# A two-layer kernel whose four engines' step orders are written as strings of letters in place of a timetable

## The chip, the cores and the metric

The kernel runs on one core of one Trainium2 chip. The metric is the device time of one execution in microseconds (us). Five engines work side by side, each in the order of its own program: TensorE (PE; its weight loads are shown as PEld), VectorE (DVE), ScalarE (ACT), GpSimd (POOL) and SyncE (SP), which here issues DMAs. They wait for each other by semaphores.

## What is computed

Two transformer layers on two batches (1024 tokens, 128 channels, float32). Both layers are modulated by a small vector; layer 0 has a second-order Taylor attention and a top-2 mixture of eight experts, layer 1 an attention in which only the 34 queries of largest norm per head are computed, and a top-1 mixture of eight matrices.

```python
h = layernorm(x) * (1 + ca) + sa
x = x + ga * taylor_attention(h)                       # stages A, B
h = layernorm(x) * (1 + cb) + sb
x = x + gb * experts_top2(h)                           # stages C (router), D (experts)
h = layernorm(x) * (1 + ca1) + sa1
x = x + ga1 * attention_of_top_queries(h)              # stages E, F (search), G
h = layernorm(x) * (1 + cb1) + sb1
x = x + gb1 * expert_top1(h)                           # stages H (router), I (experts)
```

## The kernel before

All weights and x stay in SBUF. The work is cut into nine stages, A to I, each once per batch. For every engine a stage is a Python generator (`stage_a` to `stage_i` in each engine's block); between two `yield`s stands a **step**, some instructions with their waits. A step is named here by its stage, a small letter for batch 0 and a capital for batch 1, and its number from 0, as "DVE c5"; step 0 is what stands before the first `yield`, often nothing. Each engine runs the steps of up to three stages interleaved, and the order in which the program is written down is the order in which the engine issues: a step that waits holds up all behind it on its engine.

In the old kernel the order comes from the class `Timetable` (L95 to L151): `TIMES` gives planned times at marks of each stage, every `yield` a place in its stage, `BEHIND` an offset per engine and `BEFORE` which stage must follow which. `lead` orders PE (delaying a step whose PSUM bank or input is planned to be busy), `follow` the other engines. Nothing of it is computed on the chip.

PSUM has eight banks, used as rings: two for transposes (T), two for products (M), one each for sums (U), gate, up and down. `take` gives out a bank on PE and waits until its last readers have freed it; `ready` and `freed` are the readers' side, `moved` waits until a product has been copied away.

The steps that matter here:

- Stage A, per tile t of 128 tokens: PE projects q, k, v (L475), ACT scales them into `ext` (L904 to L908, "heads"), DVE multiplies pairs into `feat` (two steps per tile, L1308 to L1311), PE adds to the state (L492, L497) and transposes the features (L422), ACT copies them back (L920). `feat` has two buffers. DVE A0 is the norm's statistics (L1267), A3 the root-mean-square scale (L1295 to L1297), which ACT's first heads wait for.
- Stage B: PE B1 to B3 attention products, B4 and B6 transposes of them (and a product), B5 and B8 transposes of the result, B7 and B9 output projection; DVE b5 and b6 add the residuals (L1330).
- Stages C and H: norm (DVE steps 0 to 2: statistics, variance, normalising) and router (DVE steps 3 to 8; step 4 the maximum, 5 after ACT's exponential, 7 the search for the indices, L1381, 8 the weights). PE's router products have eight columns (L576).
- Stage D, 16 expert steps per batch: PE step n has gate and up of expert step n-2 (L604) and down of n-4 (L614), ACT step n the gelu and the shifted up of n-1 (L993 to L1003), DVE step n the products of n-2 (L1410 to L1428).
- Stage E: norm, projections (PE, L645, L651), norms of the queries (DVE e7). Stage F, on DVE alone: fourteen searches in the query norms (L1463 to L1475). Stage G: PE g3 to g10 gather the chosen queries with masks that DVE g2 to g9 make (L1496), g11 to g21 scores and transposes of probabilities, g23 a transpose (L756), g24 the way back to tokens, g25 and g26 the output projection; DVE g24 and g25 are its residuals; ACT does penalties (L1045), exponentials (L1051) and copies (L1059).
- Stage I, 16 masked steps: DVE masks the input (L1608), PE multiplies (L821).

POOL scales weights of layer 1 in stage F (L1171) and adds a bias to x (L1187). SP loads the inputs, takes the routing weights through DRAM to all partitions (`wb`), and stores the result.

Of the kernel before, what the change touches and what calls it, by code (L numbers as in the profile page):

```python
# [13 lines left out]
P = 128  # L14
B, N, D = 2, 1024, 128
# [49 lines left out]
TIMES = {("A", 0): (0.33, 19.0, 30.85, 49.8, 51.45), ("B", 0): (46.64, 53.32, 60.34),  # L65
# [8 lines left out]


BEHIND = {("ACT", "A", 0): -2.87, ("DVE", "A", 0): -5.89, ("ACT", "B", 0): -0.54, ("DVE", "B", 0): -2.4, ("ACT", "C", 0): 0.0,
# [7 lines left out]

BEFORE = {(name, b): [(chr(ord(name) - 1), b)] if name > "A" else [] for name, b in TIMES}

BEFORE["D", 1] += [("D", 0)]
BEFORE["E", 0] += [("B", 1)]  # L90
BEFORE["F", 1] += [("F", 0)]
BEFORE["G", 1] += [("G", 0)]


class Timetable:  # L95

    def __init__(self):
        self.late = {key: [] for key in TIMES}
        self.now = None
        self.bank_free = {}
        self.done_by = {}

    def clock(self, key, at):
        marks = TIMES[key]
        place = at * (len(marks) - 1)
        n = min(int(place), len(marks) - 2)  # L110
        return marks[n] + (place - n) * (marks[n + 1] - marks[n]) + sum(delay for start, delay in self.late[key] if start <= at)

    def follow(self, engine, stages):
        agenda = [[self.clock(key, 0.0) + BEHIND.get((engine, *key), 0.0), n, stages[key[0]](key[1]), key]
                  for n, key in enumerate(TIMES) if key[0] in stages]
        waiting = {key: list(before) for key, before in BEFORE.items()}
        while agenda:
            entry = min(agenda, key=lambda a: a[:2])
            open_stages = [e for e in agenda if e[3] in waiting.get(entry[3], ())]
            if open_stages:  # L120
                entry[0] = min(e[0] for e in open_stages) + 0.01
                continue
            waiting.pop(entry[3], None)
            at = next(entry[2], None)
            if at is None:
                agenda.remove(entry)
            else:
                entry[0] = self.clock(entry[3], at) + BEHIND.get((engine, *entry[3]), 0.0)

    def lead(self, stages, next_banks):  # L130
        agenda = [[self.clock(key, 0.0), n, stages[key[0]](key[1]), key, 0.0, "", ()] for n, key in enumerate(TIMES)]
        waiting = {key: list(before) for key, before in BEFORE.items()}
        while agenda:
            entry = min(agenda, key=lambda a: a[:2])
            time, _, steps, key, at, banks, readers = entry
            free = [self.bank_free.get(bank, time) for bank in next_banks(banks)]
            free += [self.done_by.get(product, time + 1.0) for product in readers]
            if at == 0.0:
                open_stages = [e[3] for e in agenda]
                free += [time + 1.0 if other in open_stages else self.clock(other, 1.0) for other in waiting[key]]  # L140
            if max(free, default=time) > time:
                delay = max(free) - time + 0.01
                self.late[key].append((at, delay))
                entry[0] = time + delay
                continue
            self.now = key
            step = next(steps, None)
            if step is None:
                agenda.remove(entry)
                continue  # L150
            at, banks, readers = step if isinstance(step, tuple) else (step, "", ())  # L151
            entry[0], entry[4:] = self.clock(key, at), [at, banks, readers]


def adaln_two_layers(nc, a, out):
    with ExitStack() as ctx:
# [198 lines left out]
        plan = Timetable()  # L355
# [8 lines left out]
        RING_OF = {"T": "T", "M": "M", "U": "U", "g": "gate", "u": "up", "d": "down"}  # L364

        def next_banks(letters):

            return [RING[RING_OF[c]][(turn[RING_OF[c]] + letters[:i].count(c)) % len(RING[RING_OF[c]])]
                    for i, c in enumerate(letters)]

        def take(ring, key, until, readers=1):
# [44 lines left out]
        def _(pe):  # L416
            mm = nc.tensor.matmul

            def transposes(srcs, key, until, rows=P):
                ps = take("T", key, until)  # L420
# [32 lines left out]
            def stage_a(b):  # L453
                yield 0.05, "T", ()
                if b == 0:
                    pe.wait_ge(consts, N_IDENT)
                norm(0, b, 0, 0.06)
                yield 0.1, "T", ()
                norm(0, b, 1, 0.11)
                if b == 0:  # L460
                    yield 0.13, "gu", ()
                    gates(0)
                yield 0.2, "M", ()

                pe.wait_ge(sq_ready, (b + 1) * NBLK)
                ps = take("M", ("ss", b), 0.21)
# [1238 lines left out]
```

## Time and profile before

| | us |
|---|---|
| timed runs, median of 3 | 392.55 (390.93 to 394.7) |
| the profiled execution | 390.99 |
| its span | 389.0 |
| TensorE's mean granted clock | 0.908 of full speed |

| engine | busy us of the span | share |
|---|---|---|
| PE | 322.8 | 83% |
| DVE | 262.6 | 68% |
| ACT | 201.3 | 52% |
| POOL | 22.6 | 6% |

A line of the timeline gives the start, the duration, the engine, the line of the kernel, the operation, what it writes and reads, the shape and the count; in brackets the time that the engine had been idle before it and what it waited for. A line with a count merges neighbours of one kind.

### The profile page before, as it was taken

The page shows a single profiled execution, that of the slowest core. Times are in us where ns is not written, and L with a number is a line of the kernel's source. Part 1 is how long each engine was busy: PE and PEld are TensorE (multiplying, and loading weights), DVE is VectorE, ACT ScalarE, POOL GpSimd, SP SyncE. Part 2 cuts the span into 40 slices and gives each one's busy share as a digit, 9 for nine tenths or more (in the row PEclk, how much of TensorE's full clock was granted, in tenths as well). Part 3 has the DMA queues.
Part 4 walks back from the last instruction along what each step waited for, and adds up shares of the span by engine and source line. Part 5 has one row for each costly group of instructions (what it writes and reads, how often), then busy time and mean ns, then how long its engine had stood idle before and what let it go on. Part 6 is the DMA issues. An engine that isn't in the chain of part 4 may idle for free. (4 is left out here: it accounts for less than half of the span.)

```text
span 389.0 us, 6554 instructions
## 1 busy us (share of the span) xinstructions
PE 322.8 (83%) x2467; PEld 220.3 (57%) x2467; DVE 262.6 (68%) x731; ACT 201.3 (52%) x362; POOL 22.6 (6%) x46
## 2 busy tenths in 40 slices
PE   5768868687999999958797799886937689979996
PEld 5646534465656546746463474655524536857895
DVE  3857834675867636685799986665699777555664
ACT  2458836378585434455674458996216327326000
POOL 8000000000000000002900000002000000000000
PEclk9959999979699999985999899999976589999899
DMA  8730000000042202000311221000000000000101
GB/s 253 155 82 2 3 0 2 0 2 2 3 145 75 108 8 102 0 3 3 109 54 56 78 87 54 2 0 3 0 0 2 0 3 0 2 2 27 29 1 56
DMA packets 15735, 14.66 MB, mean 38 GB/s; under 512 B 4757, under 2 KB 13401, under 8 KB 15705
## 3 DMA queue, kind: packets, MB, share of 16 engines
q1 hardware_dynamic: 14840, 13.20, 11.0%
q10 hardware_dynamic: 864, 1.05, 0.9%
q8 instruction: 20, 0.33, 0.4%
q14 instruction: 11, 0.08, 0.1%
HBM read 13.13 MB, written 1.11 MB: 37 GB/s over the span
## 5 line engine op out<-in xcount | busy, mean ns | idle before, releaser
L604 PE MATMUL psum<-hT,gup 128*128 128x512 f32 x128 | 63.5, 620 | 0.0
L614 PEld LDWEIGHTS psum<-downg,act_sb 128*128 128x128 f32 x256 | 33.5, 194 | 21.0 <-issue 11.3
L614 PE MATMUL psum<-downg,act_sb 128*128 128x128 f32 x256 | 34.7, 280 | 5.5 <-DVE act_sb L1428 5.3
L993 ACT ACTIVATE t_sb<-psum,gub 128x512 f32<-128x512 f32 x32 | 22.0, 687 | 31.0 <-PE psum L604 20.6
L821 PE MATMUL psum<-ewg,hm 128*128 128x128 f32 x256 | 34.5, 290 | 2.3 <-DVE hm L1608 2.2
L821 PEld LDWEIGHTS psum<-ewg,hm 128*128 128x128 f32 x256 | 32.2, 200 | 7.2 <-DVE hm L1608 3.7
L604 PEld LDWEIGHTS psum<-hT,gup 128*128 128x128 f32 x128 | 23.0, 199 | 20.5 <-issue 18.6
L920 ACT ACTIVATE featT<-psum 128x512 f32<-128x512 f32 (+1 forms) x48 | 23.7, 525 | 15.8 <-PE psum L422 15.2
L1608 DVE SCALAR_TENSOR_TENSOR hm<-psum,hT 128x512 f32<-128x512 f32 x32 | 21.8, 689 | 12.7 <-PE psum L821 11.1
L422 PE MATMUL psum<-ident,feat 128*128 128x128 f32 x160 | 27.3, 310 | 1.8 <-ACT featT L920 1.8
L1410 DVE SCALAR_TENSOR_TENSOR t_sb<-t_sb,wb 128x512 f32<-128x512 f32 x32 | 21.9, 683 | 7.2 <-ACT t_sb L993 4.4
L422 PE MATMUL psum<-ident,xn 128*128 128x128 f32 x64 | 12.6, 343 | 16.1 <-issue 7.8
L422 PEld LDWEIGHTS psum<-ident,feat 128*128 128x128 f32 x160 | 19.6, 156 | 5.7 <-ACT featT L920 4.7
L492 PE MATMUL psum<-feat,v 128*32 128x128 f32 x256 | 12.6, 325 | 10.3 <-DVE feat L1311 10.2
L1330 DVE TENSOR_TENSOR x_sb<-x_sb,psum 128x512 f32<-128x512 f32 x16 | 10.8, 681 | 15.2 <-PE psum L614 6.7
L422 PEld LDWEIGHTS psum<-ident,xn 128*128 128x128 f32 x64 | 9.2, 176 | 19.1 <-issue 13.5
L1309 DVE TENSOR_TENSOR feat<-ext 128x1024 f32<-128x1024 f32 x16 | 19.5, 1218 | 0.0
L1311 DVE TENSOR_TENSOR feat<-ext 128x1024 f32<-128x1024 f32 x16 | 19.5, 1217 | 0.0
L492 PEld LDWEIGHTS psum<-feat,v 128*32 128x32 f32 x256 | 7.2, 126 | 21.1 <-DVE feat L1311 17.0
L1051 ACT ACTIVATE srow<-srow,rowst 128x1024 f32<-128x1024 f32 (+1 forms) x10 | 11.4, 1143 | 9.4 <-DVE rowst L1527 9.4
L475 PE MATMUL psum<-wqkv,hT 128*128 128x384 f32 x32 | 15.9, 590 | 0.2 <-DVE x_sb L1330 0.2
L858 ACT ACTIVATE xn<-x_sb,sd 128x128 f32<-128x128 f32 x32 | 13.2, 485 | 4.1 <-DVE sd L1278 4.1
(215 smaller groups left out, 605.4 us busy)
## 6 DMA issues: line engine op xcount, KB each, us to landing
wb<-w_rows SPq DMA_DIRECT2D x16, 512.0 KB, 3.6
x_sb<-in_L_attn_x_dram SPq DMA_DIRECT2D x4, 256.0 KB, 5.8
gup<-_L_ffn_gate_up_proj_dram SPq DMA_DIRECT2D x1, 1024.0 KB, 6.3
out_dram<-x_sb SPq DMA_DIRECT2D x4, 256.0 KB, 2.4
featT<-in_L_wmod_dram ACTq DMA_DIRECT2D x2, 384.0 KB, 3.5
downg<-in_L_ffn_down_proj_dram SPq DMA_DIRECT2D x1, 512.0 KB
ewg<-in_L_ffn_expert_W_dram SPq DMA_DIRECT2D x1, 512.0 KB
wqkv<-in_L_attn_w_kv_dram ACTq DMA_DIRECT2D x1, 128.0 KB, 4.9
```

The source lines that it names most:

```text
L422: last = nc.tensor.transpose(ps[0:rows, i * P:(i + 1) * P], src, ident[:, :])
L475: filled(mm(ps[:, 0:3 * D], hT[:, cols(b, t)], wqkv[:, :], start=True, stop=True), ("qkv", b, t))
L492: mm(sums[Q * i:Q * (i + 1), r * STW:r * STW + P], v0[:, g % NF, h, :], f[:, H0 + h], start=(t == 0 and r == 0), stop=(t == TB - 1), skip_ ...
L604: filled(mm(ps, gup[:, e, c:c + I], hT[:, bcols(b, k)], start=True, stop=True), key)
L614: last = mm(sums[k][:, t * P:(t + 1) * P], act_sb[:, i % 2, t * P:(t + 1) * P], downg[:, b, e, :], start=False, stop=(e == E - 1), skip_gr ...
L821: last = mm(sums[k][:, t * P:(t + 1) * P], hm[:, i % 2, t * P:(t + 1) * P], ewg[:, b, e, :], start=False, stop=(e == E - 1), skip_group_ch ...
L920: freed(fn(featT[:, t, c:c + w, :].rearrange("p c w -> p (c w)"), ps[:, 0:w * P], ACT.Copy), ("featT", b, t, n))
L993: freed(fn(t_sb[:, i % 2, :], ready(act, key), ACT.Gelu_apprx_sigmoid, bias=gub[:, 0, e:e + 1]), key)
L1309: v.tensor_tensor(f[:, 0:HALF // 2], own[:, 0:HALF // 2], rolled[:, 0:HALF // 2], ALU.mult)
L1311: v.tensor_tensor(f[:, HALF // 2:HALF], own[:, HALF // 2:], rolled[:, HALF // 2:], ALU.mult)\
L1410: v.scalar_tensor_tensor(out=t, in0=t, scalar=GLU_LIMIT, in1=wb[:, group % WSLOTS, e % 2, :], op0=ALU.min, op1=ALU.mult).then_inc(moe_tw, 1)
L1608: ins = v.scalar_tensor_tensor(out=hm[:, i % 2, :], in0=ps, scalar=float(e), in1=hT[:, bcols(b, k)], op0=ALU.is_equal, op1=ALU.mult)
```

## The change

The timetable goes: `TIMES`, `BEHIND`, `BEFORE` and `Timetable` with `clock`, `follow` and `lead`, and in `take` the two lines that fed it. Every `yield` loses its place in time, every helper the argument for it. Instead `ORDER` holds one string per engine, and a new `follow` takes one step of the stage and batch that each letter names. The instructions of a step, its waits, the buffers and the banks' rings are not edited. (A stage's last letter also ends its generator; some letters are empty steps.)

```diff
-TIMES = {("A", 0): (0.33, 19.0, 30.85, 49.8, 51.45), ("B", 0): (46.64, 53.32, 60.34),
...
-class Timetable:
...
+ORDER = {
+    "PE": ("aaaaaaaaaaaaaaaaaaaaaaabbAbbbAbAbbbAbcAAAAcAAcAAcAAAAcddAAddAAdAdAddBBddBdBdBBddBBdBdBddddCeCCCe"
+           "eeeCDDeeDeeDeeDDDDfDfDDgDgDgggggggggDggDggDDggggDgDgDEggEEEEEgEEEEEggFgFhhhGhhhGGGGGGGGGGGGGGGGG"
+           "hGiGiGiGiiGiGiGGiGiHiiHHiHHiHiiiiiHIIIIIIIIIIIIIIIIII"),
+    "ACT": ("aaaaaaaaaaaaaaaaaaaaaaaaaaaaaAaaaaabbAAbbbAbAbAAcAAAcAcAcAAAcAAAcAAAAAAcAdAdAAAdAdAAddAdBddBdBdB"
+           "BddBdBddCdeCCCCeeCeeCDDDeeeDgDDDDDDDgDggDgDgDgDggDggDgEgggEEEEEEEghhhGhhhhGGhGGGGGGhGGGGGGHHHHHHHH"
+           "H"),
+    "DVE": ("aaaaaaaaaaAaaaaaaaaaaabAAbbbbbAbAAccAAcAAAAcccAAccAcAAdAdAAdddAdddBdddBBddBBBdddBdCCddCdeeeCCCC"
+           "CCeeeeDDDeDfffDfDfffffDffDfffDfgDDgggDggggggDggDggggDggDgDgDggDDEEEgEEEgEEFFFFFgFghFhFFhFFFFFFGh"
+           "GGGGGhGGhGGGhGGGGhGhGiGGGGiiGiiGiGiiGiGHHiHiiiiHHiHiHiHHIiIIIIIIIIIIIIIIIII"),
+    "POOL": ("ffFF"),
+}
+def follow(engine, stages):
+    running = {}
+    for c in ORDER[engine]:
+        if c not in running:
+            running[c] = stages[c.upper()](int(c.isupper()))
+        next(running[c], None)
+    assert all(next(steps, None) is None for steps in running.values())
...
-            if plan.now:
-                plan.bank_free[bank] = plan.done_by[key] = plan.clock(plan.now, until)
...
-                yield 0.05, "T", ()
+                yield
...
-            plan.lead(dict(A=stage_a, B=stage_b, C=stage_c, D=stage_d, E=stage_e, F=stage_f, G=stage_g, H=stage_h,
-                           I=stage_i), next_banks)
+            follow("PE", dict(A=stage_a, B=stage_b, C=stage_c, D=stage_d, E=stage_e, F=stage_f, G=stage_g, H=stage_h,
+                           I=stage_i))
```

The old order, worked out from the timetable and written in the same letters:

```
"PE": ("aaaaaaaaaaaaaaaaaaaaaaabbbbAbAbAbbbAbAAAAccAAcAAcAAAAcAddAddAAdAdAdddddBBBdBBdBdBdBBdBddddCeCCCe"
       "eeeCDDDeeeDeeeDffDDDDDDDggDgggggggggDggDggDggDggDgDgDgEgEEEEEEEEEEgFFggghhhhhhGGGGGGGGGGGGGGGGGG"
       "hGGiiiGiGiGiGiGiGiGiHiHHiHHiHiiiiiHIIIIIIIIIIIIIIIIII"),
"ACT": ("aaaaaaaaaaaaaaaaaaaaaaaaaaaaaaaaaabbbAAbAbAbAbAAAAAccAcAcAAAcAAAAcAAAAAcAdAdAAdAAdAAdAddddBdBBdB"
       "BddBdBdddCCCCeCeeCeeCDDDeeeDDDDDDDDgDggDggDgDgggDgDggggEEEEEEEEghhhhhhhGhGGGGGGGGhGGGGGGHHHHHHHH"
       "H"),
"DVE": ("aaaaaaaaaaaaaaaaaaaaaabAAAbbbbbbAAAAcAccAAAAccAAccAcAcAAddAAddAdddddBddBdBddBBdBBddddCCCdeeeCCCC"
       "CCeDDeeeDeDfffDfffDffDfffDfffDfDDggDgggggggggDggDggDggDggDgDggDDEEEgEEEEEgFFFFFggFhhFhFFFFFFFFhG"
       "GhGGGGGGhGGGhGGGhGGhGGGGiiGGiiiGiGiiiGGHHiHiiiHiHiHiHiHHiIIIIIIIIIIIIIIIIII"),
"POOL": ("ffFF"),
```

Leaving out empty steps, the order differs at 12 places on PE, 8 on ACT, 28 on DVE and nowhere on POOL. Those that the prediction comes to:

| engine | old order | new order |
|---|---|---|
| DVE | a10 ... a21 A0 | A0 a10 ... a21 |
| DVE | b6 A3 | A3 b6 |
| DVE | A6 c0 A7 c1 | c0 c1 A6 A7 |
| DVE | A12 A13 c5; A14 c7; A15 c8 | c5 A12 A13; c7 A14; c8 A15 |
| ACT | A18 c5 | c5 A18 |
| PE | d8 d9 d10 B1 B2; d11 B3; d12 B5; d14 B7 | B1 d8 d9 B2 d10; B3 d11; B5 d12; B7 d14 |
| DVE | d11 B2; d13 B3 B4 d14 B5; B6 d15 | B2 d11; B3 B4 B5 d13 d14; d15 B6 |
| DVE | d17 C0 C1 | C0 C1 d17 |
| PE | D2 e5 e6; D3 e8 | e5 e6 D2; e8 D3 |
| DVE | f4 f5 D5; D6 f8 | D5 f4 f5; f8 D6 |
| PE | g15 g16 D16 | D16 g15 g16 |
| ACT | g8 D15 | D15 g8 |
| PE | E6 E7 E8 E9 E10 g23 | g23 E6 E7 E8 E9 E10 |
| DVE | h1 F6; h2 F7 F8 | F6 h1; F7 F8 h2 |
| DVE | h4 G2 G3 G4 G5; h7 G14 | G2 G3 G4 G5 h4; G14 h7 |
| PE | i2 G20; i3 G21; i7 G25; i8 G26 | G20 i2; G21 i3; G25 i7; G26 i8 |
| DVE | i1 G20; G21 i2; i8 G24 | G20 i1; i2 G21; G24 i8 |

## Rows read from the trace of the kernel before

**Rows 1.** The page's first part: busy us of each engine, its share, instructions.

```profile
PE 322.8 (83%) x2467; PEld 220.3 (57%) x2467; DVE 262.6 (68%) x731; ACT 201.3 (52%) x362; POOL 22.6 (6%) x46
```

**Rows 2.** Stretches: bounds, length; busy PE, PEld, DVE, ACT, POOL; PEclk; DMA share; GB/s.

```profile
73.00:105.00 32.00, 24.46 (x286) 18.20 (x286) 24.76 (x82) 21.55 (x54) 0.00 (x0) 0.79 0.01 1
...
105.00:166.00 61.00, 60.90 (x360) 36.68 (x361) 36.33 (x70) 33.52 (x56) 0.00 (x0) 1.00 0.21 70
...
196.00:226.00 30.00, 24.75 (x109) 15.22 (x107) 28.19 (x43) 16.36 (x24) 0.00 (x0) 0.94 0.18 68
```

**Rows 3.** The timeline of batch 0's feature loop around tile 3, and DVE A0.

```profile
32.19 0.29 DVE L1308 TENSOR_TENSOR feat<-ext 128x128 f32<-128x128 f32 x1 [0.58 <-ACT ext L905]
...
33.54 1.22 DVE L1311 TENSOR_TENSOR feat<-ext 128x1024 f32<-128x1024 f32 x1
...
35.61 0.64 PE L492 MATMUL psum<-feat,v 128*32 128x128 f32 x16
...
52.97 1.64 DVE L1267 BATCH_NORM_STATS2 stats<-x_sb 128x6 f32<-128x128 f32 x8
```

**Rows 4.** The timeline at the start of batch 1's feature loop.

```profile
71.17 0.18 ACT L893 ACTIVATE rms<-psum 128x8 f32<-128x8 f32 x1 [1.08 <-PE psum L468]
...
71.97 0.81 PE L475 MATMUL psum<-wqkv,hT 128*128 128x384 f32 x2
...
72.17 0.69 DVE L1330 TENSOR_TENSOR x_sb<-x_sb,psum 128x512 f32<-128x512 f32 x1 [2.85 <-PE psum L549]
...
73.60 0.47 ACT L904 ACTIVATE ext<-psum,rms 128x256 f32<-128x256 f32 x1 [2.26 <-DVE rms L1297]
...
76.99 1.08 PE L492 MATMUL psum<-feat,v 128*32 128x128 f32 x16 [3.10 <-DVE feat L1311]
...
81.98 1.08 PE L492 MATMUL psum<-feat,v 128*32 128x128 f32 x16
```

**Rows 5.** The timeline where the router of batch 0 meets that loop; last, the searches.

```profile
94.67 0.23 DVE L1366 TENSOR_TENSOR lg<-lg,lred 128x64 f32<-128x64 f32 x1
...
94.82 1.28 ACT L966 ACT_TABLE_LOAD   x1
...
97.42 1.08 PE L492 MATMUL psum<-feat,v 128*32 128x128 f32 x16 [2.39 <-DVE feat L1311]
...
102.41 1.08 PE L492 MATMUL psum<-feat,v 128*32 128x128 f32 x16
...
363.71 1.11 DVE topi L1381 x8
```

**Rows 6.** The timeline at the second norm of batch 1 and its router.

```profile
170.90 1.62 PE L422 MATMUL psum<-ident,xn 128*128 128x128 f32 x8 [2.98 <-DVE xn L1281]
...
173.44 3.55 PE L576 MATMUL psum<-wr,hT 128*128 128x8 f32 x16 [0.92 <-issue]
```

**Rows 7.** The timeline where PE waits for layer 1's first large exponential.

```profile
249.23 1.09 PE L422 MATMUL psum<-ident,srow 128*128 128x128 f32 x8 [1.33 <-ACT srow L1051]
```

**Rows 8.** The timeline: the transpose g23, and the router of batch 0 in layer 1.

```profile
279.40 0.27 PE L756 MATMUL psum<-ident,om 128*128 128x128 f32 x1
...
299.25 1.92 PE L576 MATMUL psum<-w,yT 64*128 64x8 f32 x16 [0.82 <-ACT yT L1112]
```

**Rows 9.** The timeline before the gather of batch 1.

```profile
307.21 0.23 DVE L1366 TENSOR_TENSOR lg<-lg,lred 128x64 f32<-128x64 f32 x1
...
308.00 4.17 PE L683 MATMUL psum<-marks,qv 128*32 128x128 f32 x128 [1.33 <-DVE marks L1496]
```

**Rows 10.** The timeline where layer 1's attention of batch 1 ends.

```profile
346.09 0.69 DVE L1330 TENSOR_TENSOR x_sb<-x_sb,psum 128x512 f32<-128x512 f32 x1 [1.10 <-PE psum L777]
...
350.05 1.16 PE L821 MATMUL psum<-ewg,hm 128*128 128x128 f32 x8 [2.24 <-DVE hm L1608]
```

**Rows 11.** The timeline of POOL's and DVE's products at 190 us.

```profile
189.66 2.75 POOL L1171 TENSOR_TENSOR ewg<-ewg,gate 128x1024 f32<-128x1024 f32 x1
...
190.30 2.66 DVE L1428 SCALAR_TENSOR_TENSOR act_sb<-u_sb,t_sb 128x512 f32<-128x512 f32 x1
```

More of the change, by code:

```diff
@@ L61 @@
 NQ = P // Q
-TIMES = {("A", 0): (0.33, 19.0, 30.85, 49.8, 51.45), ("B", 0): (46.64, 53.32, 60.34),
[8 rows of a table removed]
-BEHIND = {("ACT", "A", 0): -2.87, ("DVE", "A", 0): -5.89, ("ACT", "B", 0): -0.54, ("DVE", "B", 0): -2.4, ("ACT", "C", 0): 0.0,
[7 rows of a table removed]
[L87 to L92, printed above, removed]
-class Timetable:
[L101 to L152, printed above, removed]
@@ L362, in adaln_two_layers, with take @@
         uses, frees = [0] * 8, [0] * 8
[L364 to L371, printed above, removed]
+        def take(ring, key, readers=1):
             bank = RING[ring][turn[ring] % len(RING[ring])]
@@ L417, in _, with transposes @@
             mm = nc.tensor.matmul
-            def transposes(srcs, key, until, rows=P):
-                ps = take("T", key, until)
+            def transposes(srcs, key, rows=P):
+                ps = take("T", key)
                 for i, src in enumerate(srcs):
@@ L423, in transposes, with norm @@
                 filled(last, key)
-            def norm(i, b, k, until):
+            def norm(i, b, k):
                 pe.wait_ge(ln_xn[i][k], (b + 1) * TPB)
-                transposes([xn[:, b, k * TPB + t, :] for t in range(TPB)], ("ln", i, b, k), until)
+                transposes([xn[:, b, k * TPB + t, :] for t in range(TPB)], ("ln", i, b, k))
             def setup():
@@ L542, in turn_out @@
                         moved(pe, ("back", b, k, n))
-                    transposes([at[:, k * TPB + t, :] for t in range(TPB)], ("atT", b, k), (0.7, 0.9)[k])
+                    transposes([at[:, k * TPB + t, :] for t in range(TPB)], ("atT", b, k))
                 def project(k):
                     moved(pe, ("atT", b, k))
-                    ps = take("M", ("wo0", b, k), (0.8, 0.98)[k])
+                    ps = take("M", ("wo0", b, k))
                     for t in range(TPB):
@@ L602, in up @@
                         key = (ring, b, k, e)
-                        ps = take(ring, key, (i + 0.3) / (len(steps) + 2))
+                        ps = take(ring, key)
                         filled(mm(ps, gup[:, e, c:c + I], hT[:, bcols(b, k)], start=True, stop=True), key)
@@ L607, in down_step @@
                     if e == 0:
-                        sums[k] = take("down", ("moe", b, k), (i + E + 2.5) / (len(steps) + 2))
+                        sums[k] = take("down", ("moe", b, k))
                         moved(pe, ("wT", 0, b))
@@ L624, in stage_d @@
                 for i in range(len(steps) + 2):
-                    yield (i + 0.1) / (len(steps) + 2), ("gu" if i < len(steps) else "") + ("d" if i >= 2 and steps[i - 2][1] == 0 else ""), \
-                        [("wT", 0, b)] if i >= 2 and steps[i - 2][1] == 0 else ()
+                    yield
                     if i < len(steps):
@@ L648, in stage_e @@
                 for k in range(NBLK):
-                    yield 0.72 + 0.1 * k, "M", ()
-                    ps = take("M", ("kT", b, k), 0.75 + 0.1 * k)
+                    yield
+                    ps = take("M", ("kT", b, k))
                     filled(mm(ps, wk1[:, :], hT[:, bcols(b, k)], start=True, stop=True), ("kT", b, k))
-                yield 0.9, "TT", [("idxcol", b - 1)] if b else ()
+                yield
                 pe.wait_ge(qn_ready, b + 1)
                 for k in range(NBLK):
-                    transposes([qn[:, b, k * TPB + t, :] for t in range(TPB)], ("qnT", b, k), 0.95, rows=H1)
+                    transposes([qn[:, b, k * TPB + t, :] for t in range(TPB)], ("qnT", b, k), rows=H1)
             def stage_f(b):
-                yield 0.0
+                yield
             def stage_g(b):
-                yield 0.001, "MMU", ()
+                yield
                 pe.wait_ge(idx_ready, b + 1)
@@ L706, in turn_probs @@
                     if c == CHUNKS:
-                        ps = take("T", ("probx", b), until)
+                        ps = take("T", ("probx", b))
                         for t in range(TB):
@@ L804, in spread @@
                     key, ring = ("expert", b, k), ("gate", "up")[k]
-                    ps = take(ring, key, 0.5 * (k + 1))
+                    ps = take(ring, key)
                     for j in range(NQ):
@@ L810, in start_sum @@
                 def start_sum(k):
-                    sums[k] = take(("down", "gate")[k], ("ffn", b, k), 0.5 * (k + 1) + 0.05)
+                    sums[k] = take(("down", "gate")[k], ("ffn", b, k))
                     mm(sums[k], wT[:, b, k, :], ebg[:, b].rearrange("p t d -> p (t d)"),
@@ L1260, in folds, with norm @@
                 freed(ins, ("gates", 0))
-            def norm(i, b, at, step):
+            def norm(i, b):
                 for t in range(TB):
@@ L1284, in stage_a @@
             def stage_a(b):
-                yield from norm(0, b, 0.0, 0.03)
+                yield from norm(0, b)
                 if b == 0:
@@ L1377, in route @@
                 n = mark(ins)
-                yield at + 4 * step
+                yield
                 dve.wait_ge(dve_step, n)
@@ L1382, in route @@
                 n = mark(ins)
[L1383 removed]
+                yield
                 dve.wait_ge(dve_step, n)
@@ L1397, in stage_c @@
             def stage_c(b):
-                yield from norm(1, b, 0.02, 0.06)
-                yield from route(0, b, rb[:, :], TOPK, 0.4, 0.1)
+                yield from norm(1, b)
+                yield from route(0, b, rb[:, :], TOPK)
             def stage_d(b):
@@ L1442, in stage_e @@
             def stage_e(b):
-                yield from norm(2, b, 0.02, 0.06)
+                yield from norm(2, b)
                 dve.wait_ge(w1_in, 16 * DMAS_W1)
                 for t in range(0, TB, 2):
-                    yield 0.33 + 0.4 * t / TB
+                    yield
                     ps = ready(dve, ("qv", b, t))
```

381 lines of the change are left out of this document (190 added, 191 removed), and 15 rows, old and new, of tables (BEHIND, TIMES).

## Prediction

> **What bounds the kernel now.** I read the page's first part, then the stretches, then the timeline around every place where a step changes sides. TensorE (PE) is busy 322.8 of 389.0 us, VectorE (DVE) 262.6 [rows 1]; no engine is the bound everywhere. From 105 to 166 us PE is busy 60.90 of 61.00 us: there a new order can gain nothing unless it shortens PE's work, and it loses only where it opens a hole. From 196 to 226 us it is DVE, 28.19 of 30 us. From 73 to 105 us neither is full (PE 24.46, DVE 24.76 of 32): a loop through ScalarE (ACT), DVE and PE sets the pace, and the granted clock is 0.79 on average [rows 2]. So a moved step is worth something only where an engine stands still for it. I put each of the 48 moves beside the timeline and asked what its engine waited for there, and who waits for the step that is now second.
>
> **What the change cannot touch.** Every engine issues the same instructions; only steps change places. No moved step issues a DMA: ACT's six loads stand in its setup and SP's queue is not written by letters. GpSimd (POOL) keeps "ffFF". PSUM banks rotate within rings, and no moved PE step passes another one of its own ring, so each keeps its bank. On ACT the moved steps pass exponentials, square roots and gelus only with Copy, Identity, Square or Relu, so the order of the functions that call for a table, and with it the count of loads, stays.
>
> **Part by part.**
>
> *DVE A0 early (+0.2).* The eight statistics of batch 1 take 1.64 us [rows 3]. They stood behind DVE a21, where DVE had nothing else to do, and now stand inside batch 0's feature loop, ahead of a10. DVE had 0.58 us of idle time there [rows 3], so the feature of tile 3, ready at 33.54 + 1.22 = 34.76 us, comes 1.64 - 0.58 = 1.06 us later, at 35.82. PE used it at 35.61 [rows 3]: 0.2 us late. Bounds: 0 if the next wait absorbs it, 1.06 if it travels whole; I take 0.2, the lateness at the reader.
>
> *DVE A3 ahead of b6 (-0.8).* A3 turns the root that ACT finished at 71.17 + 0.18 = 71.35 into the scale that ACT's first heads wait for. It was queued behind the residual b6, which began only at 72.17; the heads began at 73.60 after 2.26 us of waiting, and PE stood still 3.10 us before 76.99 [rows 4]. With A3 first, the scale is there at about 72.0; then the projection, ending 71.97 + 0.81 = 72.78, ends last. The heads start 0.8 us earlier, and so does all of the chain behind them. The cover for b6 is the same gap: its consumer is the next batch-0 statistics. These (c0, c1, some 2.5 us) now run before the products of tile 1; feature 0 is there at 76.2, the statistics end at 78.7 and the products 2.5 us later, at 81.2, where PE's state products, at 81.98 in the old run [rows 4], would begin 0.8 earlier as well: it costs nothing, but has nothing to spare. Bounds: 0 to -0.8.
>
> *DVE c5, c7, c8 ahead of the feature products (+1.3).* c5 needs the router's exponential. In the old order DVE ran the products of tile 4 from 94.81 while ACT loaded the table (94.82, 1.28 us) and took the exponential behind it [rows 5]. In the new one c5 stands at the head of DVE's queue, and behind it wait both products of tile 4, and for those PE, which is already idle 2.39 us before 97.42. ACT now takes c5 before its copy A18; the load stood ahead of its wait in the old run (94.82, before the maximum's subtraction, 94.67 + 0.23, had ended), so ACT can load during DVE's part and the exponential can be there by 95.2 rather than at some 96.4 (94.82 + 1.28 and the exponential itself). Then c5 costs the products about 0.9 us. Further on c7 (1.11 us, as the eight searches in [rows 5]) and c8 (five operations some 0.22 us apart, 1.1 us) each pass one product of tile 5: feature 5 is later by 1.5 us, where PE has 0.2 us to spare (its step began at 102.41 on the projection's end). ACT's earlier heads and PE's idle time before its next copy take back about 0.2. The loop's end is later by 0.9 + 0.4 = 1.3 us. Bounds: 0 if the products hide behind PE's half-clock projections; 2.6 if ACT loads only after the maximum (another 1.3). I take 1.3: the row shows the load ahead of its wait.
>
> *PE's attention steps among the expert steps, 125 to 160 us (0).* B1 moves two expert steps up, B3, B5 and B7 one. PE is full there and its sum is the same. The cover is the two PSUM-to-SBUF engines: with PE's step durations kept, ACT's turned copies and DVE's B1 to B5 still end before PE asks, the closest by 0.3 us. If that cover goes, an expert step waits.
>
> *DVE C0, C1 ahead of d17 (-0.3).* The statistics of batch 1's second norm no longer wait for the last product. ACT's root and DVE's wait for it are then covered by d17, and PE's transposes, which waited 2.98 us until 170.90 [rows 6], start about 0.3 us earlier: not more, since d17's 2 us now stand between the root and its reader.
>
> *185 to 265 us (0).* From 196 to 226 DVE is full, so moving D5 and D6 past searches changes no sum. Before 249.23 PE stood 1.33 us for ACT's exponential [rows 7]; D16 now fills that hole. But ACT's D15 goes before g8: its table load (1.28 us, as in [rows 5]) and three activations, some 3.3 us, now precede the copies that free the transpose banks, and PE's g18 meets that wait about 1.3 us later. Gain 1.3, given back 1.3. Bounds: -1.3 to +0.2.
>
> *PE g23 ahead of E6 (+0.2).* A transpose of 0.27 us [rows 8] goes in front of the projections that the top-k search waits for. h2, on DVE, moves behind two searches: PE's h steps come 2.4 us later, ending close to 303.9, just ahead of G1. Its eight-column products took 1.92 us at full clock and 3.55 at half [rows 6, 8]; at half they would end past G1's start by about 1.2. Bounds: 0.2 to 1.4.
>
> *DVE h4 behind G5 (-0.4).* h4's two operations (307.21 and the one before it, 0.4 us) stood between the index copies and the first mask, and PE waited 1.33 us for that mask [rows 9].
>
> *PE G25, G26 ahead of i7, i8; DVE i8 ahead of G25 (-0.9).* In the old order i8 stood ahead of G26, whose residual (346.09) held up the statistics (1.64 us, as in [rows 3]), and behind those the masked input for PE's 350.05, a wait of 2.24 us [rows 10]. G26 ends one masked step earlier, which is worth at most the 1.10 us that DVE waited for it; I take 0.9, as steps overlap (the one at 350.05 lasts 1.16 with its start). DVE's i8 fits into that wait. The rest of the swaps here exchange neighbours of which neither is waited for: 0.
>
> Sum: 0.2 - 0.8 + 1.3 - 0.3 + 0.2 - 0.4 - 0.9 = -0.7 us. The profiled execution took 390.99 us, its span 389.0 and 2.0 around it; so 390.3 for one like it. The three timed runs have a median of 392.55; the four executions together one of 391.8, and from that I take 391.1.
>
> **A lock that could move.** The product step at 190.30 took 2.66 us where its kind takes 0.69, while POOL multiplied expert weights from 189.66 to 192.41 [rows 11]; the keys' reduction behind it then set the search's start. The Trainium skill ("SBUF — State Buffer", "SBUF: two separate sides") says that a VectorE operation with two SBUF inputs and a GpSimd operation reading SBUF exclude each other, the later one waiting for the whole of the first. By that rule the row would be 192.41 plus the operation itself, about 193.1; the trace has 192.96, so it agrees. In the sum the collision stays, since the weights' arrival that starts this product moves as little as POOL's.
>
> **Rivals.** *Gains without the price:* if the c steps hide in the half-clock stretch (-1.3), the fill at 248 stays (-1.3) and PE's transposes, no longer preceded by 3 us of idle time, leave the clock up for the router's products (3.55 to 1.92, -1.6), the time is 391.1 - 4.2 = 386.9. For it: the loop's clock is only 0.79; against it: three things have to hold. *Slower, by one wait:* DVE's queue head in the loop. If ACT's load runs only after the maximum (+1.3) and c7 and c8 pass to PE in full (+2.2 less the 0.4 counted), it is 391.1 + 1.3 + 1.8 = 394.2; it decides once feature 5 comes later than PE's projection, 102.4 us. A further tile at half clock then adds to it. *Nothing moves:* every moved step was covered; 391.8. *The lock is met elsewhere:* the product at 190.30 starts before or after POOL's operation, -2.0, so 389.1; it takes a product 0.7 us earlier against POOL, or 2.1 later.
>
> **Numbers.** About 1% is what a measurement of this kernel tells from no change: here 388.6 and 396.5. Forecast 0.40; nothing moves 0.12; the lock 0.08; gains without the price 0.25; slower 0.15. All of the first three lie within 1%; of the faster rival I count its 0.25 and 0.02 of the lock as beyond 1%, of the slower one 0.12. So faster 0.27, same 0.61, slower 0.12. The range runs from the faster rival, 386.9, to the slower rival with the late router products added, 394.2 + 1.2 = 395.4.
>
> **What would show it.** A3's scale before 72.1 us and PE's wait before 77 us down to 2.3; tile 4's feature at about 98 us, and PE's step on tile 5 later than its projection; no hole in PE from 106 to 166; PE's wait for the masked input at 350 down to 1.3 or less; no hole at 248 but one near 253. Wrong it would be if a step in the full stretches waits, if the granted clock of the loop (0.79, [rows 2]) is another, or if the exponential at 95 comes after 96.

## The result, and the profile after

The changed kernel takes 394.62 us (median of 22 runs, 392.5 to 397.59), the kernel before 393.06 in as many runs beside it: a ratio of 1.0052, 95% interval [1.0028, 1.0076], so 2.0 us slower. The forecast was 391.1, some 0.7 us faster than its own base. The time lies in the range and within 1%, but on the other side. Ratios, here and below, leave out executions more than 1.5% longer than the kernel's fastest, so one need not equal that of the medians beside it; the profiles of e2, e7 and e11 below are of such longer executions.

The profiled execution took 394.46 us, its span is 392.5. The line numbers are 77 to 79 lower than before, as the timetable is gone. The first part of the page after, which answers to [rows 1]:

```profile
PE 326.5 (83%) x2467; PEld 219.9 (56%) x2467; DVE 262.0 (67%) x731; ACT 200.3 (51%) x362; POOL 22.5 (6%) x46
```

The counts are the same; PE is busy 3.7 us longer with the same 2467 instructions. Stretches of the kernel after (columns as in [rows 2]), then the one row of the kernel before that did not stand there:

```profile
73.00:105.00 32.00, 24.05 (x276) 18.08 (x274) 23.18 (x81) 20.09 (x50) 0.00 (x0) 0.85 0.00 1
105.00:166.00 61.00, 60.06 (x384) 36.00 (x384) 36.92 (x69) 33.10 (x58) 0.00 (x0) 1.00 0.21 70
196.00:226.00 30.00, 24.49 (x103) 14.56 (x102) 28.01 (x42) 16.36 (x25) 0.00 (x0) 0.94 0.19 66
...
304.00:350.00 46.00, 42.84 (x397) 29.80 (x398) 28.10 (x101) 20.20 (x30) 0.00 (x0) 0.78 0.01 2
```

```profile
304.00:350.00 46.00, 40.84 (x403) 29.37 (x403) 30.13 (x117) 19.02 (x30) 0.00 (x0) 0.88 0.01 1
```

From 304 to 350 us the granted clock is 0.78 on average instead of 0.88, and PE is busy 2.0 us longer. That is batch 1's gather and scores. (Two other stretches differ as much, 2.1 us before 54 us and 1.9 behind 350; the bounds cut the two orders at different work.) The chain of waits there, kernel after (start, duration, engine, what, line):

```profile
308.22 0.06 DVE farcol L1409
308.28 0.02 issue
308.31 2.19 ACT srow L966 x2
310.51 1.28 ACT L887
311.81 0.27 ACT lg L887
312.07 0.02 issue
312.10 0.23 DVE lred L1290
...
312.47 0.46 DVE marks L1417
...
312.98 1.30 PE psum L604 x28
```

and the same place before:

```profile
307.06 0.14 DVE lred L1365
307.19 0.02 issue
307.21 0.23 DVE lg L1366
307.44 0.43 DVE marks L1496
307.87 0.14 issue
308.00 4.24 PE psum L683 x104
```

Before, the chain goes from the masks straight into the gather. After, it leaves DVE for ACT's key maps, a table load of 1.28 us and the router's exponential, and only then comes back to the masks and to PE. In the timeline of the kernel after:

```profile
308.27 1.72 DVE L1417 TENSOR_SCALAR marks<-idx_bc,tok_id 128x544 fp32r<-128x544 f32 x4
308.31 2.19 ACT L966 ACTIVATE srow<-iota_key,farcol 32x1024 f32<-32x1024 f32 x2 [4.46 <-DVE farcol L1409]
...
308.90 3.39 PE L604 MATMUL psum<-marks,qv 128*32 128x128 f32 x96 [0.95 <-DVE marks L1417]
...
310.51 1.28 ACT L887 ACT_TABLE_LOAD   x1
311.81 0.26 ACT L887 ACTIVATE lg<-lg 128x64 f32<-128x64 f32 x1
...
312.10 0.22 DVE L1290 TENSOR_REDUCE lred<-lg 128x8 f32<-128x64 f32 x1 [0.90 <-ACT lg L887]
...
312.98 1.25 PE L604 MATMUL psum<-marks,qv 128*32 128x128 f32 x32 [0.69 <-DVE marks L1417]
...
315.24 3.62 PE L618 MATMUL psum<-kT,qselx 128*32 128x512 f32 x4 [1.01 <-DVE qselx L1428]
```

DVE's h5 waits 0.90 us for the exponential; the last masks stand behind it on DVE, and PE's gather, in one piece before [rows 9], has a hole of 0.69 us. The score products behind it take 3.62 us, where the kernel before took 1.90 for the same four. In the timeline of the kernel before, the same load stands eight microseconds ahead of its exponential, while ACT has nothing to do:

```profile
299.17 1.28 ACT L966 ACT_TABLE_LOAD   x1
...
307.47 0.26 ACT L966 ACTIVATE lg<-lg 128x64 f32<-128x64 f32 x1 [7.02 <-DVE lg L1366]
...
313.20 1.90 PE L697 MATMUL psum<-kT,qselx 128*32 128x512 f32 x4 [1.03 <-DVE qselx L1507]
```

### The profile page after: what moved, and what is told of

It is laid out like the page before. It is cut to its first block and busy times, and to the rows that moved or that the text cites. A ratio compares the mean times of both kernels' runs of the same rounds, so it can differ in the third digit from the quotient of the medians.

```text
span 392.5 us, 6554 instructions
## 1 busy us (share of the span) xinstructions
PE 326.5 (83%) x2467; PEld 219.9 (56%) x2467; DVE 262.0 (67%) x731; ACT 200.3 (51%) x362; POOL 22.5 (6%) x46
## 5 line engine op out<-in xcount | busy, mean ns | idle before, releaser
L526 PE MATMUL psum<-hT,gup 128*128 128x512 f32 x128 | 62.1, 608 | 0.0
L526 PEld LDWEIGHTS psum<-hT,gup 128*128 128x128 f32 x128 | 22.5, 195 | 21.4 <-issue 18.7
L742 PE MATMUL psum<-ewg,hm 128*128 128x128 f32 x256 | 32.6, 281 | 1.6 <-DVE hm L1529 1.6
L742 PEld LDWEIGHTS psum<-ewg,hm 128*128 128x128 f32 x256 | 30.4, 191 | 5.4 <-DVE hm L1529 2.8
L415 PE MATMUL psum<-feat,v 128*32 128x128 f32 x256 | 11.6, 305 | 10.5 <-DVE feat L1232 10.3
L345 PEld LDWEIGHTS psum<-ident,xn 128*128 128x128 f32 x64 | 8.9, 171 | 19.7 <-issue 16.1
L1232 DVE TENSOR_TENSOR feat<-ext 128x1024 f32<-128x1024 f32 x16 | 19.5, 1219 | 0.0
L1230 DVE TENSOR_TENSOR feat<-ext 128x1024 f32<-128x1024 f32 x16 | 19.5, 1218 | 0.0
```

The source lines that it names most:

```text
L415: mm(sums[Q * i:Q * (i + 1), r * STW:r * STW + P], v0[:, g % NF, h, :], f[:, H0 + h], start=(t == 0 and r == 0), stop=(t == TB - 1), skip_ ...
L526: filled(mm(ps, gup[:, e, c:c + I], hT[:, bcols(b, k)], start=True, stop=True), key)
L742: last = mm(sums[k][:, t * P:(t + 1) * P], hm[:, i % 2, t * P:(t + 1) * P], ewg[:, b, e, :], start=False, stop=(e == E - 1), skip_group_ch ...
L1230: v.tensor_tensor(f[:, 0:HALF // 2], own[:, 0:HALF // 2], rolled[:, 0:HALF // 2], ALU.mult)
L1232: v.tensor_tensor(f[:, HALF // 2:HALF], own[:, HALF // 2:], rolled[:, HALF // 2:], ALU.mult)\
```

## The experiments

Each stretch below runs from the start of one PE step to that of another, read from the timelines: **A13 to d2** holds the router in the feature loop, **G3 to i1** gather and scores of layer 1's batch 1, **i10 to H1** and **i14 to i17** the end of that attention and the masked steps behind it (where PE falls to 1.2 GHz in some kernels and not in others). One profile each; the ratio is against the kernel before on the same chip.

| kernel | ratio, interval | median us | A13 to d2 | G3 to i1 | i10 to H1 | i14 to i17 |
|---|---|---|---|---|---|---|
| before | | 393.06 | 13.92 | 19.50 | 4.65 | 4.43 |
| after | 1.0052 [1.0028, 1.0076] | 394.62 | 14.74 | 23.81 | 3.76 | 3.28 |
| e1 | 1.0014 [0.9971, 1.0058] | 395.34 | 14.75 | 19.54 | 4.65 | 4.40 |
| e2 | 1.0007 [0.9971, 1.0044] | 394.0 | 13.29 | 23.49 | 3.75 | 3.28 |
| e3 | 0.9989 [0.9958, 1.0021] | 393.08 | 14.74 | 19.73 | 3.75 | 3.27 |
| e4 | 1.0055 [1.0016, 1.0094] | 395.88 | 13.28 | 23.80 | 3.75 | 3.28 |
| e5 | 0.9987 [0.9954, 1.0020] | 391.52 | 14.74 | 19.74 | 3.76 | 3.28 |
| e6 | 1.0028 [0.9990, 1.0066] | 394.12 | 14.74 | 21.76 | 3.76 | 3.28 |
| e7 | 0.9990 [0.9953, 1.0027] | 392.66 | 13.35 | 23.46 | 3.76 | 3.28 |
| e8 | 0.9977 [0.9938, 1.0016] | 391.64 | 13.29 | 19.67 | 3.75 | 3.33 |
| e9 | 0.9954 [0.9906, 1.0002] | 390.93 | 14.74 | 19.74 | 3.75 | 3.28 |
| e10 | 1.0097 [1.0048, 1.0147] | 398.13 | 13.94 | 25.04 | 4.65 | 3.33 |
| e11 | 0.9886 [0.9811, 0.9962] | 390.77 | 13.34 | 19.74 | 3.75 | 3.28 |
| e12 | 0.9865 [0.9803, 0.9927] | 389.19 | 13.73 | 19.75 | 3.75 | 3.27 |

**e1, e2, e4: the order in two halves.** Each engine's string is cut where both orders have issued the same steps.

```diff
-"PE": new, "ACT": new, "DVE": new
+"PE": new[:157] + old[157:], "ACT": new[:152] + old[152:], "DVE": new[:167] + old[167:]
```

> The new order on every engine up to layer 1's value transposes of batch 0 (before 265 us), the old one behind. The waits read from the two traces give this part: A3 ahead of b6 -0.8, the router in the loop +0.7 to +1.3, C0 and C1 ahead of d17 -1.2, D16 and D15 +0.3, another +0.3 at D8. Theory 'the loss is behind 265 us': 0 to -1 us against the kernel before. Theory 'the loss is the router in the feature loop': +1 to +2 us. Theory 'only the granted clock fell otherwise': no difference from the kernel before beyond the interval.

```diff
-"PE": new, "ACT": new, "DVE": new
+"PE": old[:157] + new[157:], "ACT": old[:152] + new[152:], "DVE": old[:167] + new[167:]
```

> The old order up to 265 us, the new one behind: batch 0's norm behind the searches, the exponential h7 behind the key maps, the residual G25 and G26 earlier. Theory 'the loss is behind 265 us': +2 to +3 us against the kernel before, with PE's wait for the second norm of batch 0 10 us instead of 7.5 and its masked products interrupted once for 0.7 us. Theory 'the loss is the router in the loop': -0.5 to +0.5 us (late norm +0.5, mask +0.5, G26 -0.9).

```diff
-"PE": new, "ACT": new, "DVE": new
+"PE": old[:102] + new[102:], "ACT": old[:104] + new[104:], "DVE": old[:83] + new[83:]
```

> The old order up to 166 us (feature loops, mixing, PE's attention steps among the expert steps), the new one behind. Theory 'the loss is behind 265 us': +1 to +2 us against the kernel before, as C0 and C1 take some 1 off and the end adds 2 to 3. Theory 'the loss is the router in the loop': -1 us.

The times of e1 and e2 tell neither half from nothing (intervals 0.7 to 0.9% wide), and e2's misses what was expected of the late loss; e4 is slower, 1.0055. The rows say more: G3 to i1 is 19.5 us with the old rear and 23.5 to 23.8 with the new one, and the rear gives 2 us back at its end (i10 to H1 and i14 to i17), which the expectation for e2 had counted only in part. So the largest loss that the rows show lies behind 265 us, in one stretch; which half the net 2 us come from, these times do not show.

**e3: the whole group undone.** On DVE the late norm and h4, on ACT the exponential h7. ACT's h7 is one of the eight moved steps of ACT; it does not stand in the table above the prediction.

```diff
-DVE  F5 g25; F6 h1; F7 F8 h2; G2 G3 G4 G5 h4
+DVE  g25 F5; h1 F6; h2 F7 F8; h4 G2 G3 G4 G5
-ACT  G1 G2 h7
+ACT  h7 G1 G2
```

> The new order with one group undone: on DVE g25, h1, h2 stand ahead of the searches F5, F6, F7 again and h4 ahead of the masks, on ACT the exponential h7 ahead of the key maps. Theory 'the loss is the late norm and exponential': the whole +2 us against the changed kernel goes, so 0 us or up to -0.9 against the kernel before. Theory 'the loss is elsewhere': +1.5 to +2 us against the kernel before, as the changed kernel.

The loss is gone: 0.9989, and G3 to i1 is back at 19.73.

**e5, e6: its two parts apart.**

```diff
-DVE  G2 G3 G4 G5 h4
+DVE  h4 G2 G3 G4 G5
-ACT  G1 G2 h7
+ACT  h7 G1 G2
```

> The new order with only h4 (DVE) and h7 (ACT) put back: h4 ahead of the first mask, the exponential ahead of the key maps, so its table load stands in ACT's idle time ahead of it. In the changed kernel the stretch from the first gathered tile (G3) to the experts of batch 0 (i1) takes 23.81 us, in the old order 19.5. Theory 'the hole before the last gathered tile keeps TensorE at 1.2 GHz': the hole of 0.7 us goes, the stretch falls to 19.5 to 20.5 us, the time by 3 us against the changed kernel. Theory 'the late norm does it': the stretch falls by the hole alone, to 23 us, and the time by 0.5 us.

```diff
-DVE  F5 g25; F6 h1; F7 F8 h2
+DVE  g25 F5; h1 F6; h2 F7 F8
```

> The new order with only the second norm of batch 0 put back on DVE: g25, h1, h2 ahead of the searches F5, F6, F7. Theory 'the late norm shifts TensorE's level-1.2 stretch into the score products': the stretch G3 to i1 falls from 23.81 to about 20.2 us (0.7 of hole stays), the time by 2.5 to 3 us against the changed kernel. Theory 'the hole does it': the stretch stays at 23 to 24 us; g26 to G3 goes from 21.9 back to 22.5, so the time is that of the changed kernel or 0.6 us more.

With only h4 and h7 put back the stretch is 19.74 us and the ratio 0.9987: this pair is enough. (The two were only moved together, so what each does alone is not shown.) With only the norm put back the hole stays (0.69 us) and the stretch is 21.76, between the two expectations. In this profile the granted clock is 0.50 from 305 to 315 us, 1.00 from 315 to 321, when the scores run (1.90 us), and 0.50 again from 322 to 328: the same hole costs less. That its price depends on where TensorE's level stands when it comes is a reading of this one profile.

**e9: the wait taken from the masks' path.** The exponential and its load stay late; only DVE's h5, which waits for them, goes behind the last mask.

```diff
-DVE  G6 G7 h5 G8 G9
+DVE  G6 G7 G8 G9 h5
```

> The changed kernel with one further step moved: DVE's h5, which waits for the exponential, goes behind the last mask (G9), into the time in which DVE waits for the gathered rows. The exponential and its table load stay late, where the change put them; only the masks no longer stand behind them. Theory 'the hole is what costs': no wait of PE before the last gathered tile, G3 to i1 at 19.3 to 19.8 us instead of 23.8, 3 to 4 us less than the changed kernel (so -1 to -2 against the kernel before). Theory 'the late table load costs in another way' (ACT's key maps and exponentials behind it): G3 to i1 stays above 22 us.

Timeline of e9:

```profile
309.32 4.45 PE L604 MATMUL psum<-marks,qv 128*32 128x128 f32 x128 [0.94 <-DVE marks L1417]
...
310.94 1.28 ACT L887 ACT_TABLE_LOAD   x1
...
312.52 0.22 DVE L1290 TENSOR_REDUCE lred<-lg 128x8 f32<-128x64 f32 x1
...
314.77 1.90 PE L618 MATMUL psum<-kT,qselx 128*32 128x512 f32 x4 [1.00 <-DVE qselx L1428]
```

The load is as late as in the changed kernel, yet the gather is in one piece again (x128), the scores take 1.90 us, the stretch 19.74 and the ratio is 0.9954. So it is the hole that costs, not the load's place.

**e10: the group alone, on the order of before.**

```diff
-DVE  h4 G2 G3 G4 G5
+DVE  G2 G3 G4 G5 h4
-ACT  h7 G1 G2
+ACT  G1 G2 h7
```

> The order of before with that one group alone: h4 behind G5 on DVE, h7 behind G2 on ACT. Theory 'the hole is what costs, and more with the late norm': G3 to i1 goes from 19.5 to 21.7 us as with the late norm put back, the first mask is 0.4 us earlier: +1.5 to +2 us against the kernel before. Theory 'it costs only together with the late norm': G3 to i1 at 20.2 (hole of 0.7 alone), +0.3 us.

1.0097, some 3.8 us, more than expected, from a hole of 0.69. The profiles of before and e10 happen to be alike until the hole. Stretches of before, then of e10 (columns as in [rows 2]):

```profile
54.00:62.00 8.00, 7.49 (x39) 2.49 (x40) 3.40 (x22) 2.95 (x8) 0.00 (x0) 1.00 0.01 2
301.00:307.00 6.00, 2.87 (x14) 2.58 (x13) 4.03 (x14) 0.00 (x0) 0.00 (x0) 0.54 0.00 0
312.00:323.00 11.00, 9.61 (x54) 4.64 (x44) 9.22 (x51) 4.51 (x7) 0.00 (x0) 0.84 0.00 1
323.00:329.00 6.00, 5.75 (x38) 3.67 (x37) 3.92 (x11) 3.90 (x8) 0.00 (x0) 1.00 0.00 0
```

```profile
54.00:62.00 8.00, 7.52 (x40) 2.49 (x40) 3.40 (x22) 2.95 (x8) 0.00 (x0) 1.00 0.00 0
301.00:307.00 6.00, 2.82 (x14) 2.52 (x13) 4.03 (x14) 0.07 (x1) 0.00 (x0) 0.54 0.00 0
312.00:323.00 11.00, 9.99 (x52) 4.09 (x43) 6.72 (x41) 2.66 (x4) 0.00 (x0) 0.50 0.01 2
323.00:329.00 6.00, 6.00 (x27) 4.38 (x28) 4.02 (x14) 3.02 (x6) 0.00 (x0) 0.52 0.00 0
```

Up to 307 us both have the same granted clock. In both it is near its lower level, 1.2 GHz (0.54), when the gather begins. Before, PE gathers for 4.17 us without a break and the stretch behind it has 0.84, then 1.00; in e10 the gather is broken and both stretches behind it stay at 0.50 and 0.52. The scores run at 1.2 GHz, and G3 to i1 takes 25.04 us instead of 19.50. Of those 5.5 us the hole itself is 0.69.

**e7: the router in the loop undone.**

```diff
-DVE  c5 A12 A13; c7 A14; c8 A15
+DVE  A12 A13 c5; A14 c7; A15 c8
-ACT  c5 A18
+ACT  A18 c5
```

> The new order with the router steps put back behind the feature products: c5, c7, c8 on DVE, c5 on ACT. By the waits, A13 to A14 goes from 7.02 to 6.28 us and A14 to d2 from 7.73 to 7.0 to 7.6: the time falls by 0.8 to 1.4 us against the changed kernel. Theory 'the loop hides them (projections at half clock)': no change. G3 to i1 stays at 23.8 us by both.

A13 to d2 falls from 14.74 to 13.35 us, as expected; the ratio is 0.9990, where the changed kernel's is 1.0052. That is 2.4 us, more than the 1.4 of the stretch, and the rest is not placed.

**e8: one move alone, on the order of before.**

```diff
-PE   i7 G25; i8 G26
+PE   G25 i7; G26 i8
-DVE  i8 G24
+DVE  G24 i8
```

> The order of before with one move of the new one alone: PE's G25 and G26 one expert step earlier, DVE's i8 behind G24. Theory 'the end gains in two places': i10 to H1 from 4.65 to 3.75 us (the wait) and i14 to i17 from 4.43 to 3.28 (no stretch at 1.2 GHz there), together -2 us against the kernel before. Theory 'only the wait goes': -0.9 us, i14 to i17 at 4.4.

Both places gain in the profile, 0.90 and 1.10 us; the time, 0.9977, has an interval that holds no change as well as the expected 2 us.

**e11, e12: what gains, kept.**

```diff
-DVE  G2 G3 G4 G5 h4; c5 A12 A13; c7 A14; c8 A15; g15 D14; g17 D15; G20 i1; i2 G21
+DVE  h4 G2 G3 G4 G5; A12 A13 c5; A14 c7; A15 c8; D14 g15; D15 g17; i1 G20; G21 i2
-ACT  G1 G2 h7; c5 A18; D15 g8
+ACT  h7 G1 G2; A18 c5; g8 D15
-PE   D16 g15 g16; G20 i2; G21 i3
+PE   g15 g16 D16; i2 G20; i3 G21
```

> The changed kernel without the groups that lose by the rows: h4/h7, the router ahead of the feature products, D16 ahead of g15 with D15 ahead of g8, and the swaps of G20, G21 with i1 to i3 go back to the old order. Theory 'what is left gains as read': A5 to A13 -1.1, d18 to e4 -0.9 to -1.7, i10 to H1 -0.9, i14 to i17 -1.1, together -3 to -5 us against the kernel before. Theory 'gains in front are given back where TensorE's level falls': -1 to -2 us.

```diff
-DVE  h4 G2 G3 G4 G5 G6 G7 h5 G8 G9
+DVE  G2 G3 G4 G5 h4 G6 G7 G8 G9 h5
-ACT  h7 G1 G2
+ACT  G1 G2 h7
```

> The version that keeps what gains: as the kernel e11_kept, but h4 and h7 stand late as in the changed kernel, with h5 behind the last mask as in e9_h5_behind. Theory 'the hole was the price of h4 and h7': G3 to i1 19.7 us, G1 to G3 2.9, A13 to d2 13.3, D15 to g19 14.4, i10 to H1 3.75; 2 to 4 us less than the kernel before. Theory 'each gain is given back at the next stretch at 1.2 GHz': no more than 1 us less than before.

0.9886 and 0.9865 [0.9803, 0.9927]: e12 is 5.3 us faster than the kernel before by its ratio and 4.4 by the medians (e11: 4.5 and 2.4), from six executions each. That is the upper end of the expected 2 to 4 us or more, and it beats both kernels. The second diff is against e11. The gains that stay in e12 stand in the changed kernel too; there the hole and the router outweighed them.

## Why the prediction missed its sign

**The step that failed** is "DVE h4 behind G5 (-0.4)". It asked what h4 held up (the first mask) and not what follows h4: ACT's h7, moved behind two key maps, and DVE's h5 behind that. What it named came true: PE's wait for the first mask fell from 1.33 [rows 9] to 0.95 us. But the table load of that exponential stood at 299.17 us in the old run, in ACT's idle time, and stands at 310.51 in the new one, on the path. "The order of the functions that call for a table, and with it the count of loads, stays" was right (16 loads in both) and beside the point: in ACT's order this load stands directly ahead of its exponential in both kernels, and moved with it. The Trainium skill ("ScalarE: Activation LUTs", "What ACT_TABLE_LOAD costs") gives 1.28 us for a load and 1.38 more for a drain at every switch; here the key map ends at 308.31 + 2.19 = 310.50, the load runs from 310.51 to 311.79 and the exponential starts at 311.81, so the trace shows the load's 1.28 and no time for a drain.

The size came from a second omission: the term was priced as a wait. All six profiles with the hole have G3 to i1 at 21.8 to 25.0 us, all eight without it at 19.5 to 19.75; the means are 23.6 and 19.7, so 3.9 us, of which 0.69 is the hole; the rest goes with PE's longer time at 1.2 GHz. Added to the sum, +3.9 turns the forecast of -0.7 into +3.2, where +2.0 was measured.

The other terms, by the rows of the kernel after:

```profile
76.83 0.47 ACT L825 ACTIVATE ext<-psum,rms 128x256 f32<-128x256 f32 x1 [1.52 <-PE psum L398]
...
80.31 0.64 PE L415 MATMUL psum<-feat,v 128*32 128x128 f32 x16 [2.46 <-DVE feat L1232]
...
100.49 1.08 PE L415 MATMUL psum<-feat,v 128*32 128x128 f32 x16 [3.12 <-DVE feat L1232]
...
106.00 0.65 PE L415 MATMUL psum<-feat,v 128*32 128x128 f32 x16 [0.46 <-DVE feat L1232]
...
171.51 1.16 PE L536 MATMUL psum<-downg,act_sb 128*128 128x128 f32 x8 [1.87 <-DVE act_sb L1346]
...
172.86 1.31 PE L345 MATMUL psum<-ident,xn 128*128 128x128 f32 x8 [0.18 <-DVE xn L1202]
...
175.10 1.92 PE L498 MATMUL psum<-wr,hT 128*128 128x8 f32 x16 [0.93 <-ACT hT L786]
...
256.19 1.06 PE L345 MATMUL psum<-ident,srow 128*128 128x128 f32 x8 [1.68 <-ACT probT L980]
...
297.49 1.94 PE L345 MATMUL psum<-ident,xn 128*128 128x128 f32 x8 [10.48 <-issue]
...
305.98 0.51 PE L588 MATMUL psum<-idxexp,ones_r 16*128 16x512 f32 x2
...
354.66 1.16 PE L742 MATMUL psum<-ewg,hm 128*128 128x128 f32 x8 [1.35 <-DVE hm L1529]
```

- **A0 early (+0.2):** not seen. PE's steps a10 to a22 take 22.14 us after, 22.46 before. The stretch ahead of them is taken up below.
- **A3 ahead of b6 (-0.8):** right in its mechanism; the heads at 76.83 now wait for PE's projection and no longer for the scale, PE's wait is 2.46 us for 3.10 [rows 4]. A5 to A13 takes 19.6 to 20.1 us in the nine profiles with this move and 21.0 to 21.2 in the five without; between the six of them that agree in their granted clock up to there (see below) it is -1.1, of which the wait is 0.6. All nine have the whole new front, so the share of this one move is not shown.
- **c5, c7, c8 ahead of the products (+1.3):** right, place and size. PE's wait is 3.12 us for 2.39 [rows 5], the next step's 0.46 for none, and A13 to d2 costs 0.8 to 1.5 us.
- **PE's attention steps among the expert steps (0):** right. From d2 to the end of d18 all fourteen profiles have 58.34 or 58.35 us.
- **C0, C1 ahead of d17 (-0.3):** right in sign, too small. d17's products do stand between the root and its reader, as said: the root ends at 170.10 us, the reader starts at 171.38. But counted from the last gate and up products (162.82 before, 165.97 after), the statistics start 2.6 us earlier (166.63 and 167.18), more than the step had reckoned with. PE's wait is split in two (1.87 and 0.18, for 2.98 [rows 6]); the end of d18 to C1 falls from 4.42 to 3.22 us in nine of the ten profiles with the move, and to 3.91 in e4. The last condition of the faster rival was met as well: the router products at 175.10 take 1.92 us for 3.55 [rows 6]. Yet from the end of d18 to D15 the kernel after gains 1.2 us in all (75.44 for 76.67), so what came on top was given back on the way.
- **D16 into the hole before 249 (0):** gained and given back as described, at 256.19 with 1.68 us of waiting: D15 to g19 is 14.71 us for 14.39, +0.3 (undone in e11 and e12: 14.39 and 14.40; in e1, where PE falls to 1.2 GHz there, 16.28).
- **g23 ahead of E6 (+0.2):** PE's wait before the norm's transposes grew from 7.55 to 10.48 us, and G1 then starts without a wait, right behind the router products, as the step said. From g26's end to G3 the six profiles with norm and h4 both late take 21.9 to 22.6 us (mean 22.2), the three of the old order 22.5: -0.3, with the first mask's 0.4 in it. The transpose itself gains: E6 to g24 takes 5.15 us for 5.87 where PE's level does not fall; g23, now ahead of E6, takes 0.1 of that (it starts at 276.39, E6 at 276.50), so some -0.6, which had been taken as a cost.
- **G25, G26 ahead of i7, i8 (-0.9):** right to 0.01: 2.24 us [rows 10] became 1.35. What it missed is i14 to i17 behind it, another -1.1, as PE no longer falls to 1.2 GHz there: 3.3 us in all eleven profiles with the move, 4.4 in two of three without (in the third, e10, the level falls at 356 us, ahead of i14).
- **The swaps priced at 0:** G20 and G21 ahead of i2 and i3 cost 0.28 us (i1 to G22, 7.64 for 7.36; undone in e11 and e12: 7.36).
- **The lock:** still met; DVE's product at 192.12 takes 2.53 us beside POOL's from 191.41 to 194.09, as in [rows 11].

The slower rival had the right kind of mechanism, a DVE queue held by an exponential's load, in the wrong place: the feature loop, where the load did stand ahead of its wait. That its 394.2 comes close to the measured 394.62 is luck.

**What stays open.** The terms as measured (-1.1, +1.1, -1.2, +0.3, -0.6, -0.3, +3.9, +0.3, -0.9, -1.1) add up to about +0.4 us; +2.0 [1.1, 3.0] was measured. The rest is not placed. The time up to A5, which holds A0 and ACT's b2 and b3 behind A1 and A2, is 73.0 to 75.2 us in the five profiles with the old front and 74.9 to 78.2 in the nine with the new (73.00 in that of the kernel before, 76.97 in that of the kernel after). The means differ by 2.2 us, enough for the rest. But kernels of one order differ there by 2 us too, and it goes with where PE is at 1.2 GHz: six profiles agree in their granted clock (1.00 from 18 to 28 us, 0.79 from 54 to 62), and of these the two with the old front (e4, e8) reach A5 at 75.1 and 75.2, the four with the new (e1, e5, e6, e9) at 74.9 to 75.7. The kernel after has 0.57 from 54 to 62. Whether the new front brings this about or it was chance is not shown, as the front was not tried by itself.

## What to carry to other kernels

When a step is moved, follow the chain that it feeds to the next engine and back: whatever stands in the queue behind the reader of its result moves too, and a table load moves with its function out of the idle time that hid it. Before a step that waits on another engine is put ahead of work that feeds PE, look whether it could stand behind that work (e9's single move took back the whole loss). A hole in PE's work is not to be priced by its length where the rows around it show PE coming out of its lower level.

## What was not expected of the hardware

A gather of some 4.5 us, broken by 0.69 us, cost 2 to 5.5 us in all. In five of the six profiles with the break TensorE is still at 1.2 GHz for all or most of the first scores behind it (3.25 to 3.62 us for four products); in e6 and in all eight without the break they take 1.90.

Two executions of the same instructions do not have their stretches at 1.2 GHz in the same places. The kernels before and e8 issue in one order up to 340 us; in before the granted clock is 0.51 from 18 to 28 us and 1.00 from 54 to 62. Before (18 to 28 us), then e8:

```profile
18.00:28.00 10.00, 6.86 (x48) 4.07 (x46) 6.79 (x11) 4.13 (x12) 0.00 (x0) 0.51 0.46 116
```

```profile
18.00:28.00 10.00, 7.80 (x55) 5.68 (x55) 7.47 (x12) 3.48 (x11) 0.00 (x0) 1.00 0.49 112
54.00:62.00 8.00, 7.16 (x29) 1.65 (x31) 2.37 (x19) 2.04 (x5) 0.00 (x0) 0.79 0.00 0
```

and A5 comes at 73.00 us in the one, 75.16 in the other. The Trainium skill ("TensorE: Matmul & The Clock Gate", "What's actually happening") says that the watch on TensorE's activity that sets its clock runs freely and is not reset when a kernel starts; these rows are in line with that, as the same instructions have their slow stretches in other places. So what one profile of each kernel can compare is single stretches, and of these only the ones that come out alike in several profiles.
